# Two-layer attention and expert kernel: the first attention's maxima moved ahead of the later queries, unread bf16 products in TensorE's waits

### What does this kernel compute?

```
v, k, q = (_feature_map(x) for x in (values, keys, layernorm(x)))   # exp(z), exp(-z) per head, z = x @ fm_w.T + fm_b
scores = einsum('nqhd,nkhd->nhqk', q, k) / sqrt(128)                # 16 heads of 16 exponentials each
attn = softmax(scores);  out = einsum('nhql,nlhd->nqhd', attn, v)
x = x + out.reshape(N, S, 256) @ fc_w.T + fc_b
```

### What does the change do?

- The max jobs of batch 0 are split 6, 5, 5 and set between the queries: six jobs before `queries(1)`, five before `queries(2)`, five before `queries(3)`, on PE and on DVE.
- PE issues `fill(n)`: products of the bf16 identity by itself, 128x512, into bank 7, that nobody reads. One stands ahead of each of the 16 max jobs, two each ahead of the transposes of the keys of batches 2 and 3, and 14 ahead of the loop; 34 in all.
- The transposes of the keys (16 in a row before) are split by batch, each ahead of that batch's queries, all into bank 6.
- `round_queries` goes from POOL to DVE, in four pieces of 128x512 each behind its own exponential. It makes batch 0's `qh` too, so ACT no longer takes those exponentials twice. In the loop it stands in the iterations with g = 3 for batches 2 and 3.
- `kb` of batch 0 goes from DVE to POOL; POOL makes those of batches 1 to 3 only when all 16 pieces of `xn` are done.
- DVE takes the statistics of batches 2 and 3 at the start, ahead of the normalisation of batch 1.
- ACT takes one exponential of a single column, `warm`, at the start, so that its table is loaded before the keys' product is done.

```diff
@@ POOL
             g.wait_ge(act_kst, NG)
-            spread_keys(1)
+            spread_keys(0)
             layernorm_rstd(0, 2)
-            round_queries(1)
             layernorm_rstd(0, 3)
-            for b in range(2, NB):
+            g.wait_ge(dve_xn, NB * NI)
+            for b in range(1, NB):
                 spread_keys(b)
-            round_queries(2)
             add_bias(0)
...
-            round_queries(3)
@@ DVE
+            def round_queries(b):
+                for g in range(NG):
+                    v.wait_ge(act_qs, NG * b + g + 1)
+                    v.tensor_copy(qh[:, b % 2, g, :], qs[:, b, g, :]).then_inc(dve_qh, 1)
...
             layernorm_apply(0, 0)
-            v.wait_ge(act_kst, NG)
-            v.tensor_tensor(kb[:, 0, :, :]...
+            for b in range(2, NB):
+                v.wait_ge(ld_x[b], 16)
+                layernorm_stats(b)
             layernorm_apply(0, 1)
...
+                if g == NI - 1 and b + 2 < NB:
+                    round_queries(b + 2)
@@ ACT
+            s.wait_ge(ld_l0, 16)
+            s.activation(warm[:, 0:1], fmb, ACT.Exp)
...
-            copy_xT(0, 0, bank[0])
-            queries(0, qh[:, 0], act_qh)
-            queries(0, qs[:, 0], act_qs)
...
+            for b in range(NB):
+                copy_xT(0, b, bank[0 if b == 0 else 6])
+                copy_vx(b)
+                if b == NB - 1:
+                    copy_mT(0)
+                queries(b)
@@ PE
+            def fill(n):
+                for _ in range(n):
+                    mm(bank[7], identb[:, :], wide(identb[:, :].unsqueeze(1), P, 4, P))
...
+            for n in range(0, 6):
+                fill(1)
+                max_job(0, n)
+            turn_keys(1)
             queries(1)
...
+            fill(14)
```

More of the change, by code:

```diff
@@ L891, in _, with copy_vx, queries @@
                 s.activation(kst[:, g, :], bank[g][:, 0:NB * KEYS], ACT.Exp, bias=bz[:, 0:1], scale=sgn).then_inc(act_kst, 1)
-            for b in range(NB):
+            def copy_vx(b):
                 s.wait_ge(pe_vt, b + 1)
-                s.activation(Vx[:, b, :], bank[4 + b][0:KEYS, :], ACT.Copy).then_inc(act_vx, 1)
-            def queries(b, dst, signal):
+                s.activation(Vx[:, b, :], bank[6][0:KEYS, :], ACT.Copy).then_inc(act_vx, 1)
+            def queries(b):
                 s.wait_ge(pe_z, b + 1)
                 for g in range(NG):
-                    s.activation(dst[:, g, :], bank[g], ACT.Exp, bias=bz[:, 0:1], scale=sgn).then_inc(signal, 1)
+                    s.activation(qs[:, b, g, :], bank[g], ACT.Exp, bias=bz[:, 0:1], scale=sgn).then_inc(act_qs, 1)
             def copy_mT(b):
@@ L1067, in _, with turn_keys @@
             spread(ctxT, slice(0, NB * KEYS), NB * KEYS).then_inc(pe_kz, 1)
-            pe.wait_ge(pool_ident, 1)
-            pe.wait_ge(act_kst, NG)
-            for b in range(NB):
+            def turn_keys(b):
+                if b == 0:
+                    pe.wait_ge(act_kst, NG)
+                else:
+                    pe.wait_ge(xT_ready, b + 1)
                 for g in range(NG):
-                    ins = pe.transpose(bank[4 + b][0:KEYS, g * P:(g + 1) * P], kst[:, g, b * KEYS:(b + 1) * KEYS], ident[:, :])
+                    ins = pe.transpose(bank[6][0:KEYS, g * P:(g + 1) * P], kst[:, g, b * KEYS:(b + 1) * KEYS], ident[:, :])
                 ins.then_inc(pe_vt, 1)
@@ L1183, in fold @@
                 ins.then_inc(pe_fold, 1)
+            pe.wait_ge(pool_ident, 1)
+            pe.wait_ge(act_kst, NG)
             transpose_xn(0, 0, bank[0])
+            turn_keys(0)
             queries(0)
-            pe.wait_ge(act_vx, 3)
+            pe.wait_ge(act_vx, 1)
             transpose_xn(0, 1, bank[6])
+            for n in range(0, 6):
+                fill(1)
+                max_job(0, n)
+            turn_keys(1)
             queries(1)
-            for n in range(HEADS // 2):
+            for n in range(6, 11):
+                fill(1)
                 max_job(0, n)
-            for n in range(HEADS // 2, HEADS):
+            pe.wait_ge(act_vx, 2)
+            transpose_xn(0, 2, bank[6])
+            fill(2)
+            turn_keys(2)
+            queries(2)
+            for n in range(11, HEADS):
+                fill(1)
                 max_job(0, n)
             turn_max(0)
-            pe.wait_ge(act_vx, NB)
-            transpose_xn(0, 2, bank[7])
-            queries(2)
-            pe.wait_ge(xT_ready, 2)
+            pe.wait_ge(act_vx, 3)
             transpose_xn(0, 3, bank[6])
+            fill(2)
+            turn_keys(3)
             queries(3)
+            fill(14)
             for G in range(STEPS + 2):
```

50 lines of the change are left out of this document (16 added, 34 removed).

### Where does the old version spend its time?

The page is one execution under the profiler, slowest core; times in us unless marked ns, Lnnn a source line. Parts: engine busy times, 40 slices in busy tenths (PEclk is TensorE's granted clock), DMA queues, the critical chain, the costliest instruction groups (busy, mean ns, idle before and its releaser), DMA issues.

```text
span 466.4 us, 6213 instructions
## 1 busy us (share of the span) xinstructions
PE 362.0 (78%) x1942; PEld 241.5 (52%) x1943; DVE 233.7 (50%) x706; ACT 165.5 (35%) x261; POOL 152.4 (33%) x176
## 2 busy tenths in 40 slices
PE   2474698989888966769999978643499999999940
PEld 1331223342633535335457767532388888888830
DVE  4268132331441474663643678959545555545516
ACT  2723434334234442233211345402044444444414
POOL 4127961000100121050110412315546666666420
PEclk9855555555655997876999959855599999999985
DMA  7100000000000000070000227100111111112127
GB/s 214 53 1 3 0 1 4 2 0 3 1 1 2 2 0 0 1 202 1 1 0 2 74 63 226 46 22 2 34 35 45 46 45 45 45 45 45 34 53 242
DMA packets 17015, 19.14 MB, mean 41 GB/s; under 512 B 2280, under 2 KB 11968, under 8 KB 16992
## 3 DMA queue, kind: packets, MB, share of 16 engines
q1 hardware_dynamic: 14496, 13.73, 9.8%
q0 software_dynamic: 2496, 5.12, 4.1%
HBM read 14.05 MB, written 4.65 MB: 40 GB/s over the span
## 4 chain that ended last, share of the span: by engine, by line
PE 65%; DVE 22%; ACT 4%; DMA 3%; issue 3%; POOL 1%; SPq 1%; DVEq 0%; POOLq 0%; ACTq 0%
PE ps L1052 52%; DVE xn L494 5%; PE ps L1474 4%; PE ps L1141 3%; DVE mx L539 3%; DVE stats L482 2%; DMA dnT<-y_dram 2%; PE ps L1148 1%; DVE uplo L708 1%; ACT qs L899 1%; DVE on L551 1%; PE ps L1449 1%; DVE x L717 1%; DVE mv L485 1%; PE ps L1350 1%
## 5 line engine op out<-in xcount | busy, mean ns | idle before, releaser
L337 POOL TENSOR_SCALAR rstd<-mv 128x4 f32<-128x4 f32 x16 | 4.1, 256 | 212.0 <-DVE mv L485 212.0
L447 POOL DMA_INDIRECT y_dram<-yb,dst_row x39 | 38.4, 984 | 33.7 <-DVE yb L850 33.7
L539 DVE TENSOR_REDUCE mx<-ps 128x4 f32<-128x308 f32 x64 | 28.1, 474 | 40.5 <-PE ps L1052 40.4
L441 POOL DMA_INDIRECT xg<-xn_dram,src_row x39 | 37.9, 972 | 16.8 <-PE ps L1449 9.3
L941 ACT ACTIVATE ex<-ps 77x1024 f32<-77x1024 f32 x32 | 30.9, 1015 | 34.9 <-PE ps L1052 34.9
L1052 PE MATMUL ps<-dnT,hhT 128*128 x312 | 41.4, 276 | 0.6 <-DVE yb L850 0.6
L1020 ACT ACTIVATE gl<-ps 128x512 f32<-128x512 f32 x39 | 23.3, 597 | 47.3 <-PE ps L1052 47.3
L1052 PEld LDWEIGHTS ps<-dnT,hhT 128*128 128x128 f32 x312 | 37.9, 191 | 4.1 <-issue 0.8
L1052 PE MATMUL ps<-xnT,pack 32*128 32x512 f32 (+2 forms) x72 | 32.0, 846 | 8.1 <-ACT xnT L886 7.6
L1052 PE MATMUL ps<-kb,qh 128*128 128x308 f32 x64 | 30.2, 558 | 7.6 <-DVE mx L539 7.6
L1052 PE MATMUL ps<-uphi,xghi 128*128 x78 | 35.3, 452 | 1.0 <-DVE xghi L836 0.6
(11 more groups left out here) (206 smaller groups left out, 673.6 us busy)
## 6 DMA issues: line engine op xcount, KB each, us to landing
upn<-in_L_ffn_gate_up_w_dram SPq DMA_DIRECT2D x8, 512.0 KB, 4.3
dnn<-in_L_ffn_down_w_dram SPq DMA_DIRECT2D x8, 256.0 KB, 4.6
dnT<-y_dram SPq DMA_DIRECT2D x4, 512.0 KB, 6.4
xn_dram<-xn SPq DMA_DIRECT2D x4, 256.0 KB, 2.3
out_dram<-x SPq DMA_DIRECT2D x4, 256.0 KB, 2.6
x<-in_x_dram SPq DMA_DIRECT2D x3, 256.0 KB, 3.6
xg<-xn_dram,src_row POOLq DMA_INDIRECT x39, 2.6
y_dram<-yb,dst_row POOLq DMA_INDIRECT x39, 2.3
```

The costliest lines, as they stand in the source:

```text
L441: g.indirect_dma_start(xg[:, k % XR, :], None, xn_dram, bass.IndirectOffsetOnAxis(ap=src_row[:, k:k + 1], axis=0)).then_inc(gathered[k % X ...
L447: g.indirect_dma_start(y_dram, bass.IndirectOffsetOnAxis(ap=dst_row[:, k:k + 1], axis=0), yb[:, k % 2, :], None).then_inc(scattered[k % 2] ...
L539: v.tensor_reduce(mx[:, b % 2, i, GH * g:GH * g + GH], bank[4 + n % 2][:, 0:GK].rearrange("p (j k) -> p j k", j=GH), AX.X, ALU.max).then_i ...
```

### What were the times without the change?

| | |
|---|---|
| median of 3 runs | 467.46 us (466.23 to 468.53) |
| the profiled execution's own time | 468.95 us |
| its span, first to last instruction | 466.4 us |
| mean granted clock of PE over the span | 0.767 of full speed |
| PE busy | 362.0 us (78%) |
| DVE, ACT, POOL busy | 233.7, 165.5, 152.4 us |
| `scores(0)` starts | 52.87 us |
| `scores` of iterations 4, 8, 12 start | 78.55, 110.91, 145.19 us |

### What was expected?

The loop was taken as bound by PE at 1.2 GHz, the opening by a chain of waits. 17.8 (opening) + 2.0 (clock) = 19.8 us off the median 467.46 gave 447.7, said as 448; range 434 to 457.

### Faster or slower?

Change in run time: -4.2%.

The changed kernel takes **447.71 us** (median of 4 executions, 446.81 to 448.42) against 467.67 (466.23 to 468.53) for the kernel before, run on the same chip: a ratio of 0.9575, 95% interval 0.9545 to 0.9605. The profiled execution took 447.54 with a span of 445.4, so it stands 0.2 under the median; that of before stood 1.3 above its own. The forecast was 448.0. Where executions of a kernel lie far apart I list them all, and a printed ratio is over those within 1.5% of the fastest.

A forecast was written before the change was run, and what follows sets the result against it.

The forecast's parts named there:

- the 14 products: Unread products ahead of `scores(0)`: 2.8 us at full clock, as long as the exponentials beside them, so costing nothing.
- the late roundings of batch 1: DVE's roundings under POOL's copies and biases: 1.2 to 1.9 us each, until about 34 to 36, costing nothing.
- The term of 17.8: Opening, ahead of the loop: `scores(0)` starts at 35.1, which is 17.8 us earlier.
- The largest part of the 17.8: Normalisation of batch 3, now before POOL's `kb` 1, takes 1.1 us instead of 7.5.
- 2.0 for the loop's start: Loop's start at full clock for about one and a half iterations, gaining 2 us.
- iteration 4 at 56 to 59: Sign that the forecast is right: the loop's fourth iteration comes at 56 to 59.
- 0.50 within some 7 us of 37: Sign of being right: granted clock 1.00 from about 17 to at least 37, then 0.50 within some 7 us.
- The loop begins at full clock, by the fills: Start of the loop: the unread products bring PE to full clock there.
- The clock stays up through the loop: Rival: full clock for about 14 iterations gives 30 us more, 418; a part gives 425 to 442; chance 0.17.
- The clock does not come up ahead of the loop: Rival: opening at half clock, `scores(0)` at about 44, the loop gains nothing, 459 us; chance 0.11.
- Slower: Rival: dense stretch at 218.7 to 269.8 falls to half clock; all of it gives 496, half 472; chance 0.03.
- The rules weighed: Whether PE's transposes raise the clock; batch 0 priced at half clock, 1.4 us less at full; and whether idle gaps lower it.

The follow-up runs named there:

- no_fill: Changed kernel without any of its 34 unread products: 446.2, 453.4, 455.2 and 465.7 us.
- held4: Changed kernel plus unread products: one each before scores, values, transposes, each first-group max job, all max jobs of iterations 0 and 1; median 432.15 us.
- keys_early: Changed kernel with POOL's copies of keys 1 to 3 right behind copy 0, not behind the normalisations: 453.33 us, ratio 0.9696.
- before_keys_late: Kernel before, with POOL waiting for the normalisation of batch 3 before copying keys 2 and 3: 466.34 us, ratio 0.9976.

### Why was the prediction right, and where only its sum was?

**The opening, term by term.** Expected and measured: `kst` done 8.99 / 8.78; queries of batch 0 done 13.0 / 12.8; exponentials 15.8 / 15.7; first reduction 16.3 / 16.07; PE free 18.9 / 18.25; batch 1 exponentials done 23.5 / 22.8; batch 2 28.7 / 28.1; `scores(0)` 35.1 / 34.76. A rounding 0.45 / 0.43; the 14 products 2.8 / 3.19; the late roundings of batch 1 "34 to 36" / 34.0, costing nothing. The term of 17.8 was 18.1.

**"The largest part of the 17.8" was said too strongly of the normalisation.** Alone it is 5.0 at `scores(0)`, not 6.4, because ACT was the next to be late. Counted from the first product of each trace, the change gives 17.9 at `scores(0)`. The normalisation alone gives 4.7 of that kind, one set of exponentials 3.6 (0.9 of it is clock; 2.3 was expected) and the table load 1.3, together 9.6. The other 8.3 is the order of the maxima and the full clock. The traced execution of `no_fill` gives 4.4 for the clock; the order by itself no run separated. The parts were measured in two different kernels and need not add up.

**The clock: its term failed, and two errors cancelled.** I took 2.0 for the loop's start. The sum behind it does not come out: one and a half iterations at the rates named in front of it (0.90, 0.88, 0.47 and 0.1) are 3.5; 2.0 fits only if the values and transposes that iterations 0 and 1 still lack are left out, which the text does not say. Measured it was 1.3 there (19.4 less 18.1), and over the whole loop it was -0.2 (111.48 against 111.31), since the later rises, ahead of batch 3, moved against the work. Behind the loop I had nothing in the sum, and 3.1 were gained there, 2.5 of it between iteration 15 and the dense experts. 18.1 - 0.2 + 3.1 is the 21.0 of the spans; against the medians it is 20.0, where 19.8 was forecast. That the total fits so closely is luck in this part: -0.2 and +3.1 stood in no sum. Why the clock's rises fall better behind the loop is not shown. The mark "iteration 4 at 56 to 59" was missed by 0.2 for the same reason; "0.50 within some 7 us of 37" was met at 37.83.

**The unread products.** "The loop begins at full clock, by the fills" was right of the 20, wrong of the 14.

**The rivals.** *The clock stays up through the loop* did not happen, and was possible: `held4` did it with 80 products more and came to 423 in its best executions, inside the 418 to 442 worked out for it, with 25 us off the loop where I had 30 less the price of the filling. *The clock does not come up ahead of the loop*: `no_fill` shows it in part, in the profiled execution `scores(0)` at 39.4, not 44. *Slower*: its mechanism exists. The products on `hg` took 42.1 us in the traces of both kernels and 49.0 in four of the experiments' traces, with PE fully busy at half clock for 27.2 us around their start in one of them. I had sized it at 24 to 48; seen were about 7 there, and up to 12 with the stretch ahead of it.

**The rules weighed.** The row of the keys' transposes spoke for their counting towards the clock. After the change the clock was up by 13.94, with twelve transposes and the first queries in front of it. No run has transposes alone in another place. The Trainium skill (TensorE: Matmul & The Clock Gate, Part 4) says that transposes do not count as busy for the clock; one row stands against that, and it is not settled.

On idle gaps the runs show both. In the kernel before the clock fell behind PE's idle stretch from 17.3 to 20.6, and in `keys_early` it was down from 18.8 on, within a wait of 6.56 us. But in after it fell at 37.83 with no wait of PE above 0.43 us from 30 to there (the row at 36.77), and stayed down to 102.60 with PE busy 58.4 of 64.8; and from 204.90 to 232.10 in `before_keys_late` it stayed at 0.50 with PE busy 27.20 of 27.20 us. The Trainium skill (the same page, Part 1) names idle gaps of PE as what brings the clock down. The first two falls agree with it; the fall at 37.83 and the two long stretches behind show that a PE without long gaps is not enough.

### What carries over to other kernels?

Before pricing a DVE step, look at what POOL does at that moment: beside POOL's tensor operations a DVE instruction that reads and writes SBUF, the on-chip memory (a rounding, a normalisation), lasted up to as long as one of POOL's, while the reductions out of PE's banks did not suffer. So place such pairs where the reader is far, not where the engine is free. A gain of a few us ahead of a stretch whose PE clock comes and goes is not yet a gain of the kernel: look at many executions and read the clock behind it. If PE is at 1.2 GHz while always busy, try unread products of full height and width in front of thin ones: here 80 of them, their own time included, took 25 us off a loop of 111.5. The places count too: both fillings that left out the maxima of the loop's first iterations lost the clock there in their traces. And the executions still differed by 10 to 12 us, so take many of them before you believe a time.

### What was not expected of the hardware?

- PE busy 100% of 27.2 us at half clock (204.90 to 232.10, above): that PE is always busy does not by itself bring the clock up.
- With unread products of 128x128 against 512 columns between the thin ones (scores use 17 rows, values 32 columns) the clock held for 116 us in the trace of `held4`; without them it fell at 37.83 in otherwise the same code. One costs 0.39 alone and 0.23 in a row at full clock (3.19 for 14).
- The products on `hg` last 42.1 or 49.0 us, hardly anything between or beside (42.1 to 42.3 in eight traces, 49.0 in four, 41.4 in two), as the clock comes back at their start or well inside.
- DVE's rounding of 128x512 from fp32 to fp32r: 0.43 alone, 2.3 beside POOL's copies of 128x1232, and POOL's own copy was nearly unharmed, 2.35 instead of 2.27. A reduction of 128x308 out of PE's banks took 0.49 beside the same copies and 0.46 without.
